# A gated cross-attention and quantised feed-forward block: the residual one slot late, the first rows transposed on TensorE, context and weights loaded first

**Trace summary.** How to read it: one execution, slowest core, us unless ns; L and a number is a source line. 1 busy time by engine, 2 the same in 40 slices (tenths; PEclk the granted TensorE clock), 3 DMA queues, 4 the chain that set the end, 5 groups by cost and what they waited for, 6 DMA issues and landing times.

```text
span 1161.7 us, 15477 instructions
## 1 busy us (share of the span) xinstructions
PE 1021.7 (88%) x4868; PEld 490.2 (42%) x4868; DVE 910.8 (78%) x1512; ACT 554.7 (48%) x889; POOL 142.2 (12%) x134
## 2 busy tenths in 40 slices
PE   2889998999599999999999999999200999999998
PEld 2545554555244444444444444444000344444443
DVE  6789898886788888886688889999999945555551
ACT  4353545434123333233499998766799512112220
POOL 2243556455100000000000000000000000000000
PEclk9989999999799999999999999999655999999999
DMA  9865858574856566665989993224898444444440
GB/s 257 261 136 109 218 100 207 116 177 100 190 163 185 185 199 197 182 199 203 237 275 295 300 293 155 112 90 162 189 366 294 181 153 171 165 151 156 151 175 36
DMA packets 203408, 217.68 MB, mean 187 GB/s; under 512 B 145379, under 2 KB 157795, under 8 KB 201315
## 3 DMA queue, kind: packets, MB, share of 16 engines
q1 hardware_dynamic: 201344, 216.57, 61.8%
q10 hardware_dynamic: 2018, 0.59, 0.2%
HBM read 105.98 MB, written 76.55 MB: 157 GB/s over the span
## 4 chain that ended last, share of the span: by engine, by line
PE 71%; DVE 12%; issue 9%; ACT 3%; POOL 2%; DMA 2%; ACTq 0%; POOLq 0%; DVEq 0%
PE bank L1247 43%; PE bank L1283 19%; PE bank L1299 3%; PE bank L1198 3%; PE bank L1169 2%; DVE arena L527 2%; DVE arena L383 1%; ACT arena L962 1%; PE bank L1184 1%; DMA arena<-in_L_xattn_kv_w 1%; POOL arena L1337 1%; DVE arena L507 1%; PE bank L1186 1%; DVE arena L542 1%; DVE arena L540 1%
## 5 line engine op out<-in xcount | busy, mean ns | idle before, releaser
L1247 PE MATMUL bank<-arena 128*128 x2304 | 497.5, 379 | 2.7 <-DMA arena<-arena 2.7
L1247 PEld LDWEIGHTS bank<-arena 128*128 128x128 f16 x2304 | 225.4, 98 | 274.7 <-issue 3.2
L1048 ACT ACTIVATE arena<-bank,arena 128x512 f32<-128x512 f32 x180 | 126.5, 703 | 194.2 <-PE bank L1247 190.8
L1283 PE MATMUL bank<-arena 128*128 128x512 f16 x1008 | 217.7, 379 | 0.0
L1283 PEld LDWEIGHTS bank<-arena 128*128 128x128 f16 x1008 | 98.6, 98 | 118.9
L1110 ACT ACTIVATE arena<-arena 128x1024 int16<-128x1024 f32 x42 | 48.2, 1149 | 160.7 <-DMA arena<-up_scratch 136.8
L857 DVE SCALAR_TENSOR_TENSOR arena<-arena 128x1024 int16<-128x1024 int16 x48 | 61.4, 1280 | 75.1 <-ACT arena L1110 74.7
L1198 PE MATMUL bank<-arena 128*128 128x512 f16 x384 | 90.8, 388 | 8.3 <-DMA arena<-arena 8.2
L1169 PE MATMUL bank<-arena 128*128 128x512 f16 x384 | 89.4, 384 | 7.1 <-DVE arena L527 3.3
L666 DVE TENSOR_REDUCE arena<-arena 128x1024 f32 (+1 forms) x48 | 58.4, 1216 | 40.8 <-ACT arena L1048 40.8
L1255 PE MATMUL bank<-arena 128*128 128x512 f16 x38 | 12.8, 514 | 87.7 <-DVE arena L840 80.7
(11 more groups left out here) (196 smaller groups left out, 1257.2 us busy)
## 6 DMA issues: line engine op xcount, KB each, us to landing
arena<-up_scratch SPq DMA_DIRECT2D x84, 512.0 KB, 5.0
gate_scratch<-arena SPq DMA_DIRECT2D x48, 512.0 KB, 2.7
arena<-gate_scratch SPq DMA_DIRECT2D x48, 512.0 KB, 5.1
up_scratch<-arena SPq DMA_DIRECT2D x48, 512.0 KB, 3.7
h_scratch<-arena SPq DMA_DIRECT2D x8, 1024.0 KB, 4.3
arena<-h_scratch SPq DMA_DIRECT2D x8, 1024.0 KB, 4.8
arena<-in_x SPq DMA_DIRECT2D x7, 1024.0 KB, 8.1
out<-arena SPq DMA_DIRECT2D x7, 1024.0 KB, 4.4
```

What stands on the lines that cost most here:

```text
L1048: nc.scalar.activation(STG[:, k % 3, o % 2, :], banks[o % MM][:, :], ACT.Copy, scale=(u_undo if up else g_undo)[:, o:o + 1]).then_inc(stg_ ...
L1247: last = nc.tensor.matmul(banks[o % MM][:, :], W[:, o, a, k, :], XT[:, cx, x_part, k, :], start=i == 0, stop=i == 3 * KD - 1)
L1283: last = nc.tensor.matmul(banks[par * TPC + tt][:, :], part[:, par, o, tt * P:(tt + 1) * P], WD[:, o // KD, :, a, o % KD, :], start=i == 0 ...
```

**Timings so far.**

| what | before |
|---|---|
| time, median of 3 (lowest to highest) | 1166.49 us (1165.11 to 1166.82) |
| the profiled execution's own time | 1163.87 us, its span 1161.7 us |
| busy over the span | TensorE 1021.7 us (88%), VectorE 910.8 (78%), ScalarE 554.7 (48%), GpSimd 142.2 (12%) |
| granted TensorE clock, mean | 0.955 of full speed |
| 0 to 60 us: TensorE busy | 34.7 us |
| 60 to 300 us: TensorE, VectorE busy | 221.4 us, 203.0 us of 240 |
| 300 to 320 us: TensorE busy | 12.1 us, at a granted clock of 0.73 |
| 60 to 90 us, 250 to 300 us: granted clock | 0.89, 0.97 |

**Task.**

```python
xn, mn = rmsnorm(layernorm(x)), rmsnorm(ctx)          # x (2, 2048, 512), ctx (2, 128, 512)
q = rope(einsum('BTD,NDH->BTNH', xn, q_w)) * 128 ** -0.5
k, v = rope(mn @ kv_w[0]), mn @ kv_w[1]               # one key head for the four query heads
p = softmax(where(mask, q @ k.T, MASK_FILL))
h = x + tanh(g_xattn) * einsum('BTNH,NHD->BTD', p @ v, out_w)

y = act_qdq(layernorm(h))                             # 16 bits; the scale is the largest |y| of all rows
up = act_qdq(y @ lpbq_dequant(w_up).T)                # weights: 4 bits, blocks of 32
gate = act_qdq(y @ lpbq_dequant(w_gate).T)
gate = act_qdq(gate * fixed_qdq_u16(sigmoid(gate)))
out = h + tanh(g_ffn) * (act_qdq(gate * up) @ lpbq_dequant(w_down).T)
```

**Modification.** VectorE: the residual of tile m moves from the end of slot m to slot m + 1, its statistics to slot m + 2; the two instructions of `rope` (cosine and sine table) become one of 1024 numbers a row; after the loop the statistics of the last tile begin with what the square root needs. Opening: the ScalarE queue loads kv_w without the two gates ahead of it, and half of q_w; the second chunk of x, the rope tables and out_w are issued once context and kv_w have landed; tanh is taken later. Rows 8 to 11 are normalised and transposed earlier. The output of a slot comes before the values of batch 1. Gate weights: a group every 6 slots from slot 2, in place of 7 from slot 0; their parts are loaded at slots 20, 21, 22 and 28 in place of 21, 22, 25, 26, 29 and 30. The peak of w_down is read in 12 pieces in slots in a row. The stores of h come two slots later, the last two after the loop. The first four quantised rows are transposed by TensorE (8 transposes of 128x128 fp16 for a row) and copied from PSUM by ScalarE, with 8 and then 3 matmuls of no use around them; before, they went by DMA, with 16 such matmuls. With `ADDS_FROM` = 31 the new GpSimd residual isn't used for any tile.

```diff
@@ views, banks @@
-        QC = view(72 * KB, [2, NH, CHUNK], F32)
-        QS = view(88 * KB, [2, NH, CHUNK], F32)
+        QCS = view(72 * KB, [2, 2, NH, CHUNK], F32)
+        QC, QS = QCS[:, 0], QCS[:, 1]
...
+        IDH = view(132 * KB, [P], F16)
...
+        def h_done(m):
+
+            if m < ADDS_FROM:
+                return h_ready, at(m)
+            return (ha_ready, at(m - ADDS_FROM)) if m < TILES - 1 else (h_ready, at(ADDS_FROM))
...
@@ VectorE, opening @@
-            dve.wait_ge(ld_rms, 16)
-            posted(nc.vector.tensor_scalar(RMS, RMS, 1.0, None, ALU.add))
-            marks["rms"] = n_steps[0]
...
             marks["row0"] = n_steps[0]
+            dve.wait_ge(ld_rms, 16)
+            posted(nc.vector.tensor_scalar(RMS, RMS, 1.0, None, ALU.add))
+            marks["rms"] = n_steps[0]
...
@@ VectorE, rope @@
-                for buf, k in ((QC, 0), (QS, 1)):
-                    last = nc.vector.scalar_tensor_tensor(buf[:, par, n, :], banks[QB[h % 2]][:, :], q_undo,
-                                                          TAB[:, par, k, :], ALU.mult, ALU.mult)
-                last.then_inc(roped, 1)
+                nc.vector.scalar_tensor_tensor(QCS[:, :, par, n, :], banks[QB[h % 2]][:, :].unsqueeze(1).broadcast_to([P, 2, CHUNK]),
+                                               q_undo, TAB[:, par], ALU.mult, ALU.mult).then_inc(roped, 1)
...
@@ VectorE, before the loop, in the loop and after it @@
             rope(1)
             rope_keys()
             rope(2)
+            x_stats(2 * TPC)
+            x_stats(2 * TPC + 1)
             rope(3)
             values_edge()
             row_max(0)
             values_scale()
+            x_stats(2 * TPC + 2)
+            x_stats(2 * TPC + 3)
+            x_rows(2 * TPC, 3 * TPC)
             values_low(0, 0)
             values_low(0, 1)
             row_inverse(0)
             row_max(1)
-            for n in range(2 * TPC, 3 * TPC):
-                x_stats(n)
-            x_rows(2 * TPC, 3 * TPC)
+            rope(4)
             row_inverse(1)
-            rope(4)
...
-                if m > 0:
-                    statistics(m - 1)
+                if 0 < m < ADDS_FROM + 1:
+                    residual(m - 1)
+                if m > 1:
+                    statistics(m - 2)
...
-                g, i = divmod(m, GATE_EVERY)
-                if g < 4 and i < 3:
+                if gate_turn(m, GATE_FIRST):
+                    g, i = gate_turn(m, GATE_FIRST)
                     (gate_blocks, gate_scales, gate_ints)[i](g)
-                if m == M_FIRST + 3 * M_PIECES // 2 + 1:
+                if m == M_FIRST + M_PIECES + 1:
                     dve.wait_ge(w_summed, at(M_PIECES - 1))
                     step(nc.vector.tensor_reduce(w_row, M_SUM, axis=AX.X, op=ALU.max), "w_row")
-                residual(m)
-            statistics(TILES - 1)
-
-
-            dve.wait_ge(h_stats, at(TILES - 1))
-            dve.wait_ge(steps, n_steps[0])
-            step(nc.vector.tensor_scalar(ra, var_h, 1e-5, None, ALU.add), "var_h")
+            last = TILES - 1
+            statistics(last - 1)
+            residual(last)
+            dve.wait_ge(*h_done(last))
+            step(nc.vector.bn_stats(BN_H[:, last, :], H[:, last, :]))
+            step(nc.vector.bn_aggr(MV_H[:, last, :], BN_H[:, last, :]))
+            posted(nc.vector.tensor_scalar(ra, var_h, 1e-5, None, ALU.add))
+            marks["var_h"] = n_steps[0]
+            nc.vector.tensor_reduce(hmax[:, last:], H[:, last, :], axis=AX.X, op=ALU.max)
+            nc.vector.tensor_reduce(hmin[:, last:], H[:, last, :], axis=AX.X, op=ALU.min).then_inc(h_stats, 1)
+            dve.wait_ge(h_stats, at(last))
...
@@ ScalarE @@
-            act.dma_start(gates[:, 0:1], g_xattn.partition_broadcast(P)).then_inc(ld_gates, 16)
-            act.dma_start(gates[:, 1:2], g_ffn.partition_broadcast(P)).then_inc(ld_gates, 16)
             for i in range(2):
                 act.dma_start(KVW[:, i], kv_w[i, 0].rearrange("(k p) h -> p k h", p=P)).then_inc(ld_kv, 16)
+            for n in (2, 3):
+                act.dma_start(QW[:, :, n, :], q_w[n].rearrange("(k p) h -> p k h", p=P)).then_inc(ld_qw, 16)
             act.dma_start(MU8[0:1], mask.unsqueeze(0)).then_inc(ld_small, 16)
             act.dma_start(RK, rope_k).then_inc(ld_small, 16)
-            act.wait_ge(ld_gates, 32)
-            step(nc.scalar.activation(gates, gates, ACT.Tanh), "tanh")
...
+            act.wait_ge(ld_gates, 32)
+            step(nc.scalar.activation(gates, gates, ACT.Tanh), "tanh")
             nc.scalar.activation(ca, ident[:, 0:BATCH], ACT.Exp)
             exps(0)
...
             nc.scalar.activation(ca, ident[:, 0:BATCH], ACT.Sqrt)
             root_of("var_h", "root_var_h", rb, ra)
-
+            act.wait_ge(q_ready, at(TILES - 1))
+            nc.scalar.activation(IDH, ident, ACT.Copy).then_inc(idents, 1)
+            for n in range(TPC):
+                act.wait_ge(turned, at(n))
+                nc.scalar.activation(XT[:, 0, :, :, n * P:(n + 1) * P],
+                                     banks[TURN_B[n]][:, :].bitcast(F16).rearrange("p (a k t) -> p a k t", a=2, k=KD),
+                                     ACT.Copy).then_inc(ld_xt[n], 16)
...
@@ TensorE @@
-                if m < NH:
-                    pe.wait_ge(steps, marks[f"vwl1{m - 1}" if m else f"vwl0{NH - 1}"])
-                    values(1, m)
                 for t in scores_at(m):
                     scores(t)
+                if m == 0:
+                    pe.wait_ge(steps, marks[f"vwl0{NH - 1}"])
                 output(m)
+                if m < NH:
+                    if m > 0:
+                        pe.wait_ge(steps, marks[f"vwl1{m - 1}"])
+                    values(1, m)
...
+            pe.wait_ge(idents, 4)
+            pe.wait_ge(h_ready, at(ADDS_FROM))
             pe.wait_ge(ld_wg[0], 4 * 16)
-            pe.wait_ge(xi_ready, at(0))
-            keep_running(16, W[:, 0, 0, 0, :], W[:, 0, 0].rearrange("p k c -> p (k c)"), SPARE)
+            pe.wait_ge(steps, marks["x_row"])
+            keep_running(8, W[:, 0, 0, 0, :], W[:, 0, 0].rearrange("p k c -> p (k c)"), 0)
+            for n in range(TPC):
+                pe.wait_ge(xl_ready, at(n))
+                turned_bank = banks[TURN_B[n]][:, :].bitcast(F16).rearrange("p (a k t) -> p a k t", a=2, k=KD)
+                for a in range(2):
+                    for k in range(KD):
+                        last = nc.tensor.transpose(turned_bank[:, a, k, :], XHL[:, n, a, k * P:(k + 1) * P], IDH)
+                last.then_inc(turned, 1)
+                keep_running(3, W[:, 0, 0, 0, :], W[:, 0, 0].rearrange("p k c -> p (k c)"), 0)
...
@@ SyncE @@
-            for n in range(NH):
+            for n in (0, 1):
                 sp.dma_start(QW[:, :, n, :], q_w[n].rearrange("(k p) h -> p k h", p=P)).then_inc(ld_qw, 16)
+            sp.wait_ge(ld_ctx, 16)
+            sp.wait_ge(ld_kv, 32)
             sp.dma_start(H[:, TPC:2 * TPC, :], x_src[1]).then_inc(ld_x[1], 16)
             sp.dma_start(TAB[:, 0], rope_q[0]).then_inc(ld_tab[0], 16)
             sp.dma_start(OW, out_w.rearrange("n h d -> h n d")).then_inc(ld_ow, 16)
             sp.dma_start(TAB[:, 1], rope_q[1]).then_inc(ld_tab[1], 16)
+            sp.dma_start(gates[:, 0:1], g_xattn.partition_broadcast(P)).then_inc(ld_gates, 16)
+            sp.dma_start(gates[:, 1:2], g_ffn.partition_broadcast(P)).then_inc(ld_gates, 16)
...
-            probs_turned(0)
             row_turned(2 * TPC)
             row_turned(2 * TPC + 1)
-            probs_turned(1)
+            probs_turned(0)
+            sp.wait_ge(roped, at(NH - 1))
+            sp.dma_start(TAB[:, 0], rope_q[2]).then_inc(ld_tab[0], 16)
             row_turned(2 * TPC + 2)
+            row_turned(2 * TPC + 3)
             sp.wait_ge(asteps, AS["kt1"])
             sp.dma_start(W_RAW[0], gate_src[0]).then_inc(ld_w[0], 16)
-            sp.wait_ge(roped, at(NH - 1))
-            sp.dma_start(TAB[:, 0], rope_q[2]).then_inc(ld_tab[0], 16)
-            row_turned(2 * TPC + 3)
+            probs_turned(1)
...
-                if m >= TPC and m % TPC == 0:
+                if m > TPC and m % TPC == 2 and m < TILES - TPC:
                     c = m // TPC - 1
-                    sp.wait_ge(h_ready, at(m - 1))
+                    sp.wait_ge(*h_done(m - 3))
...
-            for e in range(2):
-                for tt in range(TPC):
-                    turned_row(e * TPC + tt, e, tt)
-                if e == 0:
-                    sp.wait_ge(h_ready, at(TILES - 1))
-                    sp.dma_start(h_dram[CHUNKS - 1], H[:, (CHUNKS - 1) * TPC:, :]).then_inc(st_h, 16)
+            sp.wait_ge(*h_done(TILES - 2))
+            sp.wait_ge(*h_done(TILES - 1))
+            for c in (CHUNKS - 2, CHUNKS - 1):
+                sp.dma_start(h_dram[c], H[:, c * TPC:(c + 1) * TPC, :]).then_inc(st_h, 16)
+            for tt in range(TPC):
+                turned_row(TPC + tt, 1, tt)
...
@@ constants @@
```

(118 more changed lines are left out.)

10 lines of the change are left out of this document (3 added, 7 removed).

**Estimate beforehand.** TensorE was taken to bound most of the attention stage, the later 840 us keeping their work. Opening 2.5, DMA 5, rotation 3.5, hand-over 1.4 + 0.8 + 0.8 sum to 14 us, so 1152.5 us, range 1145 to 1161 us.

**Outcome.** Slower: a run takes 0.91% more time than it did.

| what | before | after |
|---|---|---|
| time, median | 1166.65 us (4 runs) | 1177.55 us (1175.17 to 1178.01, 4 runs) |
| ratio | | 1.0091, 95% interval 1.0074 to 1.0109 |
| profiled execution: span, granted clock | 1161.7 us, 0.955 | 1173.4 us, 0.948 |
| first gate product starts | 321.76 us | 332.42 us |

The change makes the kernel slower by 0.91%. Of the 11.7 us between the two spans, 10.7 stand before the first gate product, where the changed part ends; the last 1.0 us came after it.

What follows compares the result with a forecast made beforehand.

Steps and rivals of the forecast that it cites:

- rival for "slower": Hand-over: six gate parts held until slot 28 land late, TensorE waits 15 us or more, loop gives nothing; 1170 us, slower 0.06.
- The rotation no longer sits behind a residual that waits for its own slot's output: Attention loop: TensorE loses 4.6 us to scores waiting for the rotation; freeing it from that residual counted as 3.5 us.
- Late transposes of the probabilities: Attention loop, around 294 us: TensorE loses 8.2 us to late transposed probabilities; issuing gate parts behind them gives 5 us.
- Opening: Before the first norm rows: kv_w load, 11.18 us on the chain, some 3 us earlier; 2.5 us counted after q_w's own load.
- Hand-over: From attention to gate products: TensorE transposes give 1.4 us, shorter statistics 0.8 us, a kept TensorE clock 0.8 us.
- The transposes on TensorE: Hand-over: TensorE transposes with a ScalarE copy take about 1.8 us after the last quantised row, 1.4 us less.
- The shorter statistics: Hand-over: the shorter statistics give 0.8 us.
- The 0.8 us of clock: Hand-over: a TensorE that idles less, 6.9 us of idling before the change, keeps its clock, giving 0.8 us.
- the 18.6 us: Loop, 60 to 300 us: TensorE busy 221.4 of 240 us, so the loop can give back at most 18.6 us.

**Why the prediction was wrong.**

It forecast 14 us less (1152.5 us) with a chance of 0.9 for faster; the time rose by 0.91%. The direction, the size and the range all missed.

**The main cause was not in the sum.** The change also moved the value products of batch 1 behind the output of their slot on TensorE, and ScalarE's copy of their high part (the fp16 rounding; the low part is what it leaves over) one slot later, behind four exponentials that wait for VectorE's row maximum of that slot. VectorE's low part kept its place right behind that maximum. So in slots 1 to 4 VectorE stood idle for ScalarE with the rotation behind it, 12.3 us in all, where it had not waited for these copies before. This move alone, made in the kernel before, raised the time by 0.80% (8.7 us), with 8.6 us of such waits and the rotation of slot 4 8.2 us later; with the low part put behind the rotation and nothing else of the move undone, the changed kernel came down from 0.91% to 0.17% above the kernel before. The prediction named this move nowhere; its rival for "slower" was late gate parts, and they did not hold up the first gate product: the wait ahead of it was 0.8 us, for ScalarE's copy of the last transposed row.

On TensorE a later rotation costs in two ways, as idle time and as clock. With the move alone its idle time from 60 us to the first gate product hardly changed (28.5 us for 28.2); it was busy 240.8 us for 233.5 with the same work, at a granted clock of 0.93 for 0.96. In the changed kernel, against the same kernel with the order of the values, the pacing of the gate weights and the residual put back, which has the same matmuls, idle time was 33.1 us for 26.2 and busy time 239.3 us for 234.6.

**"The rotation no longer sits behind a residual that waits for its own slot's output", 3.5 us.** This step failed. The scores' wait for the rotation rose from 4.6 to 13.8 us. The rotation did lose that wait, and got the one for ScalarE's copy in its place, right at the front of the slot. With the residual alone put back at the end of its slot the changed kernel took 1175.87 us, a ratio of 1.0093 against 1.0091: what was taken for a gain is worth nothing while the wait for the copy stands in its place. The single rotation instruction takes 1.25 us where the two together took 1.38.

**Late transposes of the probabilities, 5 us.** TensorE's waits for them were 8.2 us before and 8.4 after. The gate parts are out of their way, but the last of the probabilities themselves came later: ScalarE's exponentials waited behind the copies of gate weights, VectorE took the inverse of a row's sum behind a residual that waited for TensorE, and GpSimd's last low part ran at 310.81 us, a few us ahead of the last output (315.42), where it had run at 294.04 before, with the last two outputs from 298.62 on. With the order of the values, the pacing of the gate weights and the residual put back, this wait is 3.0 us, but 3.4 us of a wait for a residual come in. That wait is not owed to the residual's old place: with the pacing alone put back and the residual still late, TensorE waited 1.5 us for probabilities and 4.1 us for a residual.

**Opening, 2.5 us.** The kv_w load did come off the chain, but the first normalised row began at 17.22 us in place of 16.64, and the first query at 28.92 in place of 29.06. The step took the load's 11.18 us for the only thing that ended there. Before, the load landed at 15.00 us and VectorE's root of the context's sums, which waits for ScalarE's squares, ended at 15.25. After, the load landed before 13 us, but the squares came hardly earlier (first one at 11.15 us, 11.52 before), for ScalarE was still issuing DMAs until 9.8 us; the root ended at 14.96, and the change put the addition to the RMS scale behind it.

**Hand-over, 1.4 + 0.8 + 0.8 us.** The transposes on TensorE are the one term of the right size: from the largest |y| to the first gate product it took 8.9 us for 10.2, 1.3 us less. The shorter statistics gave nothing: from the end of the last output to the largest |y| it took 5.4 us (318.18 to 323.55) for 5.0 (306.55 to 311.58), because VectorE was still at the statistics of tiles 29 and 30 until 318.53 us. The 0.8 us of clock did not come either: the 8 useless matmuls ran at a granted clock of 0.53 after a wait of 5.5 us, and in the parts before it TensorE's new waits cost clock as well. Three slices of 10 us in the changed kernel (start and end, length, busy time and instructions of TensorE, its weight loads, VectorE, ScalarE and GpSimd, TensorE's granted clock, DMA share, GB/s):

```profile
110.00:120.00 10.00, 2.46 (x11) 1.36 (x9) 7.76 (x13) 2.30 (x10) 2.00 (x2) 0.77 0.40 109
150.00:160.00 10.00, 6.55 (x26) 4.48 (x25) 9.93 (x18) 7.25 (x25) 5.54 (x5) 0.66 0.79 145
220.00:230.00 10.00, 8.22 (x38) 4.79 (x37) 9.93 (x17) 5.15 (x21) 4.78 (x3) 0.83 0.21 41
```

The clock has two levels, 1.2 and 2.4 GHz, and a mean of 0.66 is a slice with some two thirds of its time at the lower one; before, all three slices stood at 1.00 with TensorE busy throughout.

**What the sum missed besides: shares of time are not gains.** It took 8.5 us out of the 18.6 us that TensorE was idle between 60 and 300 us, and 5.5 us more at the two ends of the stage, without asking what ends next where a wait goes. With the order of the values, the pacing of the gate weights and the late residual undone, all the rest of the change, the loads, the single rotation instruction, the later gate parts, the pieces of w_down and the TensorE transposes, comes to a ratio of 0.9997 (0.9984 to 1.0011), no gain that can be measured, for terms that made up 10.5 us of the sum.

**Perhaps a smaller cause.** The gate weights' pacing: put back alone it gave the changed kernel 1173.01 us, 1.0074 for 1.0091. It moved the first group's scales from slot 1 into slot 3, where VectorE also ends the statistics of four tiles of rows (104 to 111 us: these, then the gate scales until 111.02 us, and only then the row maximum). In slot 15 the two stood together before the change as well. The two intervals overlap, so its size alone is not settled; put back together with the order of the values and the residual, it gave back some 11 us, about 4 more than the order of the values alone, and how these 4 us divide is open.

**What to carry to other kernels.**

When an instruction moves on one engine, look at who consumes its result and where that stands in the consumer's order: a producer moved one slot later asks for its consumer to move too, or the wait lands at the front of a slot with all the rest behind it. Before moving anything, write down for each engine's slot the waits across engines in order, and look for a round trip (here maximum, exponentials, copy, low part) that closes inside one slot. A wait taken off a chain gives only what lies between it and the next thing that ends there.

**What was not expected of the hardware.**

Three small VectorE instructions took six times as long as elsewhere while GpSimd was at work. The timeline of the changed kernel, VectorE and then GpSimd:

```profile
144.68 1.03 DVE L341 TENSOR_SCALAR arena<-arena 128x4 int32<-128x4 int32 x1
145.74 1.08 DVE L342 TENSOR_SCALAR arena<-arena 128x4 int32<-128x4 int32 x1
146.85 0.97 DVE L344 SCALAR_TENSOR_TENSOR arena<-arena 128x4 f32<-128x4 f32 x1
```

```profile
144.53 1.16 POOL L1414 TENSOR_TENSOR arena<-arena 128x512 f16<-128x512 f32 x1
145.64 1.16 POOL L1397 TENSOR_TENSOR arena<-arena 128x512 f16<-128x512 f32 x1
146.75 1.05 POOL L1407 TENSOR_TENSOR arena<-arena 128x512 f32<-128x512 f16 x1
```

Each ends within 0.02 us of a GpSimd instruction's end (145.71 and 145.69, 146.82 and 146.80, 147.82 and 147.80 us); at 105.03 us, with GpSimd idle, L342 took 0.17 us. Here that is 2.6 us in the slot ahead of a TensorE wait of 3.45 us for the rotation. The Trainium skill's page "SBUF — State Buffer" (Who interferes with whom) has it that VectorE and GpSimd share a pair of ports as an exclusive lock: between GpSimd and a VectorE instruction in a mode with two ports, the one that comes second fully blocks, and a VectorE instruction with two SBUF inputs contends with GpSimd's reads. The trace agrees with the blocking; which mode L341 and L342 ran in, no run here shows. A residual (L542), with one input from PSUM, ran at its usual 0.74 us beside a GpSimd instruction at 136.33 us.

ScalarE's issue of DMAs held up its own work as well: with half of q_w put on its queue, the issue of a 0.2 KB load took from 6.07 to 9.42 us, and the table load ahead of the squares began at 9.86 us, where it had begun at 5.80. These issues lie on the changed kernel's chain of waits. The squares still began 0.4 us earlier than before, because there ScalarE had waited for the load of a gate until 11.41 us.
